# Five staging buffers for the weight transposes, and a re-ordered LayerNorm at the start of a transformer block on eight cores

## The diff under test

The single staging tile becomes five: four lie in the space of `kq[0]` and one where `kst` was. The order of the weight pieces turns round: the twelve staged pieces go first, and the four of `kq[0]` last, after the stores from the buffers that they overwrite. At the start of the kernel the first input tile is loaded in four column pieces. The product of deviation and mean (the bias column of the normalisation) moves from ScalarE to VectorE, and ScalarE takes the reciprocal deviation of the next tile before it evacuates the last one. TensorE multiplies constants (into an otherwise unused PSUM bank) before and between the first four input transposes.

```diff
-    kst = A("kst", [128, 2048], BF16, offset=200704)
+    kst = [A(f"kst{i}", [128, 2048], BF16,
+             offset=16384 + 4096 * i if i < 4 else 200704) for i in range(5)]
...
+                if t == 0:
+                    for q4 in range(4):
+                        cs = slice(512 * q4, 512 * (q4 + 1))
+                        inc(sync.dma_start(xbuf[0][:, cs], d_xatt[0:128, cs]),
+                            f"xL0{q4}", 16)
...
-            def k_transpose(ft):
-                if ft < 4:
-                    sync.wait_ge(S_("qMM"), NJ)
-                    inc(sync.dma_start_transpose(
-                        kq[0][:, 2048 * ft:2048 * (ft + 1)].rearrange(
-                            "p (c n) -> p c n", c=NC),
-                        d_kr[128 * ft:128 * (ft + 1), :]), "kqL0", 16)
-                else:
-                    if ft == 4:
-                        sync.wait_ge(S_("qMM"), NJ)
-                    else:
-                        sync.wait_ge(S_("kSt"), 16 * (ft - 4))
-                    inc(sync.dma_start_transpose(
-                        kst.rearrange("p (c n) -> p c n", c=NC),
-                        d_kr[128 * ft:128 * (ft + 1), :]), "kT", 16)
+            def k_transpose(i):
+                if i == 0:
+                    sync.wait_ge(S_("qMM"), NJ)
+                if i >= 5:
+                    sync.wait_ge(S_(f"kSt{i % 5}"), 16 * (i // 5))
+                inc(sync.dma_start_transpose(
+                    kst[i % 5].rearrange("p (c n) -> p c n", c=NC),
+                    d_kr[512 + 128 * i:512 + 128 * (i + 1), :]),
+                    f"kT{i % 5}", 16)
+            def kq0_transpose(f):
+                sync.wait_ge(S_(f"kSt{f}"), 16 * (3 if f < 2 else 2))
+                inc(sync.dma_start_transpose(
+                    kq[0][:, 2048 * f:2048 * (f + 1)].rearrange(
+                        "p (c n) -> p c n", c=NC),
+                    d_kr[128 * f:128 * (f + 1), :]), "kqL0", 16)
...
             k_transpose(11)
             v_transpose(7)
-            k_transpose(12)
+            kq0_transpose(2)
             xres_load(6)
-            k_transpose(13)
+            kq0_transpose(3)
             l_transpose(2)
-            k_transpose(14)
+            kq0_transpose(0)
             xres_load(7)
-            k_transpose(15)
+            kq0_transpose(1)
...
-            for ft in range(4, NC):
-                u, f4 = ft // 4, ft % 4
-                g.wait_ge(S_("kT"), 16 * (ft - 3))
+            for i in range(12):
+                u, f4 = 1 + i // 4, i % 4
+                g.wait_ge(S_(f"kT{i % 5}"), 16 * (i // 5 + 1))
                 inc(g.dma_start(
                     d_kq[128 * u:128 * (u + 1), 2048 * f4:2048 * (f4 + 1)],
-                    kst[:, :]), "kSt", 16)
+                    kst[i % 5][:, :]), f"kSt{i % 5}", 16)
...
-                h = inc(s.mul(cc(C_NB[t]), cc(C_NB[t]), cc(C_RS[t])), "sS")
-                wt(s, h)
...
             for t in range(4):
                 norm(t)
+                if t < 3:
+                    rstd(t + 1)
                 if t >= 1:
                     at_evac(t - 1)
...
-                inc(v.tensor_scalar(cc(C_NB[t]), cc(C_MV[t]), -1.0, None,
-                                    ALU.mult), "aMu")
+                v.wait_ge(S_("aRs"), t + 1)
+                inc(v.scalar_tensor_tensor(cc(C_NB[t]), cc(C_MV[t]), -1.0,
+                                           cc(C_RS[t]), ALU.mult, ALU.mult),
+                    "aMu")
...
+            def warm(n):
+                for i in range(n):
+                    tn.matmul(pF[5][:, 0:128], ident[:, :], neg[:, :],
+                              start=True, stop=True)
             tn.wait_ge(S_("cL"), 32)
+            warm(48)
             for t in range(4):
                 a_transpose(t)
+                warm(24 if t < 3 else 8)
```

More of the change, by code:

```diff
@@ L202, in _ @@
             for t in range(NT):
-                inc(sync.dma_start(xbuf[t][:, :],
-                                   d_xatt[128 * t:128 * (t + 1), :]),
-                    f"xL{t}", 16)
+                if t == 0:
[3 more added lines that the diff above has]
+                            f"xL0{q4}", 16)
+                else:
+                    inc(sync.dma_start(xbuf[t][:, :],
+                                       d_xatt[128 * t:128 * (t + 1), :]),
+                        f"xL{t}", 16)
                 if t == 0:
@@ L276, in kq_load @@
                 if u == 1:
-                    sync.wait_ge(S_("kSt"), 16 * 12)
+                    for i in range(5):
+                        sync.wait_ge(S_(f"kSt{i}"), 16 * (3 if i < 2 else 2))
                 inc(sync.dma_start(kq[u][:, :], d_kq[128 * u:128 * (u + 1), :]),
@@ L372, in _, with rstd @@
                 wp_load(3, i)
-            for ft in range(4, NC):
-                u, f4 = ft // 4, ft % 4
-                g.wait_ge(S_("kT"), 16 * (ft - 3))
+            for i in range(12):
+                u, f4 = 1 + i // 4, i % 4
+                g.wait_ge(S_(f"kT{i % 5}"), 16 * (i // 5 + 1))
                 inc(g.dma_start(
                     d_kq[128 * u:128 * (u + 1), 2048 * f4:2048 * (f4 + 1)],
-                    kst[:, :]), "kSt", 16)
+                    kst[i % 5][:, :]), f"kSt{i % 5}", 16)
         @blk.scalar
         def _(s):
-            def norm(t):
+            def rstd(t):
                 s.wait_ge(S_("aVar"), t + 1)
@@ L386, in norm @@
                 wt(s, h)
-                h = inc(s.activation(cc(C_RS[t]), cc(C_RS[t]), AF.Exp,
-                                     scale=-0.5), "sS")
-                wt(s, h)
+                inc(s.activation(cc(C_RS[t]), cc(C_RS[t]), AF.Exp,
+                                 scale=-0.5), "aRs")
+            def norm(t):
+                s.wait_ge(S_("aRs"), t + 1)
                 s.wait_ge(S_("aMu"), t + 1)
-                h = inc(s.mul(cc(C_NB[t]), cc(C_NB[t]), cc(C_RS[t])), "sS")
-                wt(s, h)
                 if t >= 4:
@@ L470, in _ @@
             inc(s.activation(cc(C_EPS + 1), cc(C_EPS), AF.Ln), "sS")
+            rstd(0)
             for t in range(4):
                 norm(t)
+                if t < 3:
+                    rstd(t + 1)
                 if t >= 1:
@@ L475, in _ @@
             at_evac(3)
+            rstd(4)
             for t in range(4, NT):
                 norm(t)
+                if t + 1 < NT:
+                    rstd(t + 1)
                 if t >= 5:
@@ L520, in stats @@
             def stats(t):
-                v.wait_ge(S_(f"xL{t}"), 16)
+                if t >= 1:
+                    v.wait_ge(S_(f"xL{t}"), 16)
                 c0 = C_BN[t % 2]
                 for q4 in range(4):
+                    if t == 0:
+                        v.wait_ge(S_(f"xL0{q4}"), 16)
                     h = inc(v.bn_stats(cc(c0 + 6 * q4, 6),
@@ L528, in stats @@
                 h = inc(v.bn_aggr(cc(C_MV[t], 2), cc(c0, 24)), "aVar")
-                wt(v, h)
-                inc(v.tensor_scalar(cc(C_NB[t]), cc(C_MV[t]), -1.0, None,
-                                    ALU.mult), "aMu")
+                v.wait_ge(S_("aRs"), t + 1)
+                inc(v.scalar_tensor_tensor(cc(C_NB[t]), cc(C_MV[t]), -1.0,
+                                           cc(C_RS[t]), ALU.mult, ALU.mult),
+                    "aMu")
             def at_evac(t):
```

## The computation

```python
x = x + attn(layernorm(x), w_qkv, w_proj)   # x: (1, 8192, 2048) f32
x = x + ffn(layernorm(x), kernel, bias)

# attn: qkv = x @ w_qkv.T  (6144 x 2048); per 16 heads of 128:
#   softmax(q k^T / sqrt(128)) v, heads transposed before the reshape, then @ w_proj.T
# ffn:  every row of x, every column of kernel, and bias are rounded to
#   8-bit steps of their largest magnitude;  y = xq @ kq + bq;  relu;  y rounded the same way
```

## Baseline

| what | value |
|---|---|
| time, median of 3 (lowest to highest) | 673.48 us (672.07 to 677.56) |
| profiled execution: its time / span of its slowest core | 673.67 us / 672.1 us |
| spans of the 8 cores | 661.4 to 672.1 us |
| busy: PE / DVE / ACT / POOL | 605.8 / 324.7 / 225.3 / 41.0 us |
| chain that ended last: PE / DMA / SyncE's queue | 64% / 27% / 5% |
| of it, transposes into `kst` / stores from `kst` | 10.4% / 9.5% |

### One profiled run, no edit

The page is one execution under the profiler, slowest core; times in us unless marked ns, Lnnn a source line. Parts: engine busy times, 40 slices in busy tenths (PEclk is TensorE's granted clock), DMA queues, the critical chain, the costliest instruction groups (busy, mean ns, idle before and its releaser), DMA issues.

```text
span 672.1 us, 9055 instructions; the slowest of 8 cores (661.4 to 672.1 us)
## 1 busy us (share of the span) xinstructions
PE 605.8 (90%) x3216; PEld 292.9 (44%) x3216; DVE 324.7 (48%) x498; ACT 225.3 (34%) x485; POOL 41.0 (6%) x80
## 2 busy tenths in 40 slices
PE   1599999999999999999999999998679639999993
PEld 0354444444444444444445555554334214444442
DVE  4654343544444410101014568768354514788667
ACT  3771122332323300010116667775353111342211
POOL 0011000000000011110001000000000000000000
PEclk9999999999999999999999999999798868999997
DMA  8999799999999999999419896796867694222313
GB/s 258 269 162 214 151 241 223 226 208 240 247 222 227 206 166 161 156 157 149 69 37 186 149 228 125 150 220 117 184 178 170 187 282 142 95 95 86 134 62 126
DMA packets 88973, 116.00 MB, mean 173 GB/s; under 512 B 69089, under 2 KB 69089, under 8 KB 85217
## 3 DMA queue, kind: packets, MB, share of 16 engines
q1 hardware_dynamic: 77986, 75.58, 41.4%
q0 software_dynamic: 10944, 39.85, 34.6%
HBM read 109.12 MB, written 23.08 MB: 197 GB/s over the span
## 4 chain that ended last, share of the span: by engine, by line
PE 64%; DMA 27%; SPq 5%; issue 2%; DVE 1%; ACT 0%; DVEq 0%; POOLq 0%; ACTq 0%
PE pF L790 48%; PE pF L876 15%; DMA kst<-kr_spill 10%; DMA kq_spill<-kst 9%; DMA xbuf<-x_att 5%; SPq L261 2%; DMA kq<-kq_spill 2%; SPq L252 1%; DMA wqb<-wqkv 1%; SPq L239 1%; SPq L203 1%; PE pF L810 0%; DVE xr L765 0%; PE pF L811 0%; DVEq L198 0%
## 5 line engine op out<-in xcount | busy, mean ns | idle before, releaser
L790 PE MATMUL pF<-aT,wqb 128*128 128x512 bf16 x1536 | 336.3, 381 | 3.4 <-ACT aT L401 2.6
L790 PEld LDWEIGHTS pF<-aT,wqb 128*128 128x128 bf16 x1536 | 150.0, 98 | 183.2 <-issue 7.1
L876 PE MATMUL pF<-kq,xqT 128*128 128x512 bf16 x496 | 113.0, 392 | 17.2 <-DMA kq<-kq_spill 13.2
L853 PE MATMUL pF<-wpq,qT 128*128 128x512 bf16 x512 | 123.0, 386 | 0.6 <-DVE xr L605 0.6
L876 PEld LDWEIGHTS pF<-kq,xqT 128*128 128x128 bf16 x496 | 49.5, 100 | 80.7 <-issue 26.2
L853 PEld LDWEIGHTS pF<-wpq,qT 128*128 128x128 bf16 x512 | 48.5, 99 | 50.0 <-issue 4.5
L426 ACT ACTIVATE Ebuf<-pF,cols 128x128 bf16<-128x128 f32 x128 | 45.3, 367 | 39.1 <-DVE cols L586 34.0
L548 DVE CAST vT<-pF 128x512 bf16<-128x512 f32 x16 | 11.0, 690 | 80.8 <-PE pF L790 80.8
L350 POOL DMA_DIRECT2D wqb<-wqkv x48 | 26.0, 542 | 295.8 <-PE pF L790 260.2
L548 DVE CAST kT<-pF 128x512 bf16<-128x512 f32 x16 | 11.1, 692 | 63.0 <-PE pF L790 63.0
L649 DVE SCALAR_TENSOR_TENSOR tt<-pF,cols,bqb 128x512 f32<-128x512 f32 x31 | 23.2, 750 | 36.0 <-PE pF L876 36.0
(11 more groups left out here) (64 smaller groups left out, 460.0 us busy)
## 6 DMA issues: line engine op xcount, KB each, us to landing
wqb<-wqkv POOLq DMA_DIRECT2D x48, 512.0 KB, 8.0
wkf<-wkT SPq DMA_DIRECT2D x16, 1024.0 KB, 8.0
xbuf<-x_att SPq DMA_DIRECT2D x8, 1024.0 KB, 16.3
kr_spill<-kqr SPq DMA_DIRECT2D x16, 512.0 KB, 10.2
wpq<-wp POOLq DMA_DIRECT2D x16, 512.0 KB, 9.2
xr<-x_res SPq DMA_DIRECT2D x8, 1024.0 KB, 8.0
out<-xr SPq DMA_DIRECT2D x7, 1024.0 KB, 4.3
kq_spill<-kst POOLq DMA_DIRECT2D x12, 512.0 KB, 5.1
```

The costliest lines, as they stand in the source:

```text
L790: mm = tn.matmul(pF[QBANK[j]][:, :], wqb[e % NW][:, 128 * c:128 * (c + 1)], aT[:, 8192 * h + 512 * c: 8192 * h + 512 * (c + 1)], start=(c ...
L853: mm = tn.matmul(pF[SLOTB[f % 3]][:, :], sT[:, 2048 * b + 128 * m: 2048 * b + 128 * (m + 1)], wpq[u][:, 512 * m:512 * (m + 1)], start=(m = ...
L876: mm = tn.matmul(pF[y % 4][:, :], xqT[:, 2048 * k + 128 * c: 2048 * k + 128 * (c + 1)], w[:, c, :, :], start=(c == 0), stop=(c == NC - 1))
```

## Expected

TensorE was taken to bound the kernel except in two places. Nearly all 35 us back, less some 4 us of reload wait, leaves about 31 us; with 1 us allowed at the start, 642 us, between 635 and 655.

## Timing with the edit

New time over old: 0.962, so faster.

The changed kernel took 648.16 us (median of 4 runs, 644.31 to 650.93) against 672.78 us before (median of 4 runs by then). The ratio is 0.962, with a 95% interval of 0.955 to 0.969. The profiled execution took 647.04 us; its cores span 637.0 to 645.4 us, where those of before span 661.4 to 672.1 us.

The account below looks back on a forecast made before the run.

Parts of the forecast that it names:

- Where the kernel loses time: First projection part to fourth FFN part: TensorE waits of 29.7 us plus about 5.5 us of lowered clock.
- What the reload would still cost: Third FFN part: still waits some 4 us, as the reload must wait for the last projection parts.
- Nearly all 35 us back: Middle of the kernel: five buffers overlap transposes with stores and free SyncE's queue, returning nearly all 35 us.
- more than 90% of the DMA engines: Same windows: transfers squeezed into some 30 us less need over 90%; several microseconds could return as late residual tiles.
- The start: Kernel start: about nothing gained, 1 us allowed, since the changes leave the input and weight transfer sequence alone.
- 31 + 1 us: Whole kernel: about 31 us left in the middle after the reload's wait, plus 1 us allowed at the start.
- The way in which it might have ended slower: V transposes and residual loads crowded out: six later tiles about 8 us late each, about 686 us; slower 0.03.

## Afterwards

### Why the prediction was nearly right

The main cause of the gain is the overlap of the weight's transposes with its stores, which frees SyncE's in-order queue of its waits for them. With five tiles and the turned order, but the start of the kernel as before, it took 647.04 us, ratio 0.961, against 648.16 us and 0.962 for the whole change; the new start alone gave 1.002; and the turned order through the one tile gave 0.9997. Before, that queue waited 81.3 us for stores out of the one tile, and everything behind them in it came late; after, it waits for none of them. One tile more is nearly enough: two tiles gave 0.967. More tiles in the old order were not tried.

The forecast was 642 us, and the time came out at 648.16 us, inside the range but with 6 us of the forecast gain missing. Point by point:

- *Where the kernel loses time.* The prediction put the loss between the first projection part and the fourth FFN part at 35 us: 29.7 us of waits and 5.5 us of lowered clock. Right for the profiled execution: measured against the pace of slots without a wait, an average core lost 35 us there. But that execution was a long one, with a mean span of its cores of 667.3 us against 663.4 us over 18 others (661.6 to 665.2 us). About 1 us of the difference may stand at the start, so an average core usually loses about 32 us in this stretch (an estimate).
- *What the reload would still cost.* It expected some 4 us, as the reload must wait for the last projection parts. The size was right: the first three FFN parts took 14.7 us where they need 10.4, so 4.3 us are left. Of these, 3.3 us are waits for reloads (mean of the cores; 2.3 us on the slowest). Behind the wait the granted clock of the slowest core was 0.61 for 4.4 us, with matmuls at 0.43 us instead of 0.22. The reason was right only in part. On the slowest core the first reload did wait 2.1 us for a projection part. The second one, which TensorE waited for, could have gone at about 511 us by its own part, and was issued at 517.7 us, behind a transpose of activations whose issue held the queue for 9.07 us.
- *"Nearly all 35 us back".* This is the step that failed, in its size. The sum took every wait to go and the same transfers, squeezed into less time, to cost nothing. The prediction did say that they would need more than 90% of the DMA engines and that several microseconds could return, but it put none into the sum. (Its own shares, 0.77 of 60 us and 0.66 of 37 us, fill 105% of the 67 us that would be left.) The DMA share from 440 to 500 us rose from 0.77 to 1.08, and a store out of staging then took 8.0 us to land (median) instead of 5.1. An average core kept 3.3 us before the FFN. Of these, 1.2 us is a wait for the last projection tile, which all eight cores have. The other 2 us are on four cores, whose attention weights were 1.6 to 5.7 us late; on these four alone VectorE still waited for residual tiles, 2.0 to 8.1 us. That the fuller DMA made these late is argued, not shown by a run.
- *The start.* It was expected to gain 1 us at most, as it leaves the input transfers alone. It lost: with the new start alone the mean span of the cores was 665.3 us against 663.4 us, 1.9 us longer (95% interval 0.9 to 2.9), and the whole change had 641.4 us where the new staging with the old start had 638.8. In the time of the slowest core this is too small to be told from nothing (ratio 1.002, 0.999 to 1.005). In the profiled executions the unbroken qkv jobs began at 53.3 to 53.4 us with the new start and at 51.3 to 52.5 us with the old one. On the core that ended last they began at 55.95 us, against 51.34 us on the core that ended last before; 1.7 us of this is one job that took 5.30 us instead of 3.61.

In the profiled executions these terms close the account: the mean span was to fall by 31 + 1 us and fell by 26.3 us; of the missing 5.7 us, 3.3 us were kept before the FFN, 0.3 us more than expected at the reload, and 1.8 us went at the start (1 us not gained, 0.8 us lost). Over several executions the mean span fell by 22.0 us, since the profiled execution of before was 3.9 us longer than the mean of the others. The medians of the measured times, which are those of the slowest core, fell by 24.6 us.

The way in which it might have ended slower was that the freed traffic crowds out V's transposes and the residual loads. That did not happen: VectorE's waits for residual tiles, 12.4 to 25.6 us on all eight cores before, fell to 2.0 to 8.1 us on four, and TensorE waited for no transpose of V.

What slowed the start can be read from the slowest core of the changed kernel, though no run took the new start apart. Its timeline, lines in order of time (start us, duration us, engine, line, operation), from the sixth and seventh tile:

```profile
41.00 0.61 PE L797 MATMUL pH<-ident,abuf 128*128 128x128 bf16 x8
...
41.36 0.29 ACT L394 ACTIVATE cols<-cols 128x1 f32<-128x1 f32 x1 [1.14 <-DVE cols L547]
41.74 0.20 ACT L397 ACTIVATE cols<-cols 128x1 f32<-128x1 f32 x1
41.85 0.99 ACT L411 COPY aT<-pH 128x1024 bf16<-128x1024 bf16 x1
...
42.99 0.61 PE L797 MATMUL pH<-ident,abuf 128*128 128x128 bf16 x8 [1.38 <-ACT aT L411]
```

ScalarE takes the reciprocal deviation of a tile that has only just arrived (L394, L397) before it evacuates an earlier tile (L411), and the second half of TensorE's transposes waits 1.38 us for that evacuation. Before, these 16 transposes ran as one group at this place. The same wait, 1.29 to 1.39 us, shows on all eight cores in the two profiled executions with the new start, and on no core in the four with the old one. The constant matmuls did what they look made for, with no effect on the end: the 16 matmuls of the first job took 3.61 us instead of 5.83, and TensorE then waited for input tiles.

The Trainium skill states in "DMA: Bandwidth & Descriptors", section "Issuing engines are not separate DMA queues", that transfers started by SyncE, ScalarE and GpSimd run on the same 16 engines and interleave. The traces agree, as far as the stores go: with transposes from SyncE in flight beside them, GpSimd's stores out of staging took 8.0 us to land (median) instead of 5.1. The transposes into staging rose from 5.8 to 10.8 us, but that counts from the start of their issue and so holds the time for which the issue itself was held up, which the last section shows.

### What to carry to other kernels

A queue that issues in order makes every transfer behind a wait late, so a single staging tile can cost more in residual loads, on another engine's path, than in its own chain. Look at what the queue itself waits for, and at how long its own issues take: here two tiles, at 8.8 us a piece, were nearly as good as five, at 8.3, and a new order without a second tile only moved the loss. When such a gap is closed, the same transfers meet in less time: put a few microseconds of their lateness into the sum, not only into the range. And compare a profiled execution with the spans of the others before its waits are priced: here it was 4 us longer than the average.

### What the runs showed that was not expected

A transpose that is issued behind a plain load of the same queue holds the queue until about when that load lands. Lines of SyncE's queue before (start us, duration us, what); the third transpose follows a residual load:

```profile
394.81 2.07 SPq L270 DMA_TRANSPOSE kst<-kr_spill  x1
...
407.44 2.05 SPq L270 DMA_TRANSPOSE kst<-kr_spill  x1
...
469.40 0.55 SPq L246 DMA_DIRECT2D xr<-x_res  x1
470.04 7.17 SPq L252 DMA_TRANSPOSE xqT<-qx  x1
```

and after:

```profile
423.52 2.92 SPq L269 DMA_TRANSPOSE kst<-kr_spill  x1
...
426.61 0.55 SPq L253 DMA_DIRECT2D xr<-x_res  x1
427.25 10.17 SPq L269 DMA_TRANSPOSE kst<-kr_spill  x1
...
508.10 0.33 SPq L288 DMA_DIRECT2D kq<-kq_spill  x1
508.52 9.07 SPq L259 DMA_TRANSPOSE xqT<-qx  x1
517.70 0.99 SPq L288 DMA_DIRECT2D kq<-kq_spill  x2
```

The three loads landed 8.0, 11.0 and 9.6 us after the start of their issue, that is at 477.4, 437.6 and 517.7 us; the issues of the three transposes ended at 477.2, 437.4 and 517.6 us. Over the eight cores of the two profiled executions, 160 transposes were issued with a plain transfer of SyncE's queue in flight, and none of these issues ended more than 0.7 us before that transfer landed. With nothing of the queue in flight an issue took 2.0 us (median before) and 1.7 us (after). Full DMA engines alone do not explain it, since the DMA share was 0.77 around the 7.17 us of before. Why the issue waits stays open, and no run moved a load from in front of a transpose.

Before, the waits for stores mostly came right behind the residual loads and hid this: on the slowest core, from 381 to 535 us, three transposes behind plain loads took 16.2 us to issue. After, from 381.3 to 505.6 us, there are eleven, with 71.9 us, so the queue, freed of its waits for stores, now stands in the issue of transposes. In the chain of the slowest core the issue of those into staging (L269) holds 9.5% of the span, where the two transfers of the staging held 10.4% and 9.5% before.
